# Key and query projections as three fp16 products, and two of six causal masks selected by GpSimd after the exponential

### Which function is being tuned?

```python
xn = _layernorm(x)                                   # x: 32 sequences x 256 tokens x 128, fp32
q = (xn @ wq).reshape(32, 256, 2, 4, 128)            # 8 heads in 2 groups of 4
k_lat = (xn @ wk_down).reshape(32, 256, 2, 32)       # latent of 32 per group
v_lat = (xn @ wv_down).reshape(32, 256, 2, 32)
k, v = k_lat @ wk_up, v_lat @ wv_up                  # per group
scores = where(causal, q . k * 128 ** -0.5, min)
s = (softmax(scores) @ v).reshape(32, 256, 1024) @ wo
g = silu(ffn(xn))                                    # one of 8 experts, chosen for each sequence
out = x + s * g
```

### Which lines change?

The normalized, transposed rows are kept as two fp16 parts (leading part by ScalarE, remainder by GpSimd, a new instruction per sequence in the first loop) in the memory of the fp32 rows. The weights `wkd` and `A` are cut into two fp16 parts once, by VectorE. Each key or query product becomes three fp16 products that accumulate in the same bank: leading by leading, leading weight by the rows' remainder, the weight's remainder by leading. For the shifted tiles 2 and 5 the mask is no longer added by a matmul; after the exponential GpSimd selects, in place in `probs`, the elements that the causal mask keeps and writes 0 elsewhere (`cut`), and the cast of these tiles waits for it. Tiles 0, 1, 3 and 4 keep their mask matmul.

```diff
--- before.py
+++ after.py
@@ -57,17 +57,20 @@
             return ctx.enter_context(nc.semaphore(name))
 
 
-        xnT_all = sb("xnT_all", [128, B, T])
+        x_store = sb("x_store", [128, B * T])
+        xnT_parts = x_store[:, :].bitcast(f16).rearrange("p (b i t) -> p b i t", b=B, i=2)
         gate_all = sb("gate_all", [128, B, TB, D])
         v_all = sb("v_all", [128, B, TB, G, VP], f16)
         A = sb("A", [128, H * L])
         wkd = sb("wkd", [128, G * L])
+        A_parts = sb("A_parts", [128, 2, H * L], f16)
+        wkd_parts = sb("wkd_parts", [128, 2, G * L], f16)
         wvd = sb("wvd", [128, G * L])
         U = sb("U", [128, G, D])
         ident = sb("ident", [128, 128])
         identb = sb("identb", [128, 128], bf16)
         causal = sb("causal", [128, R, 128], bf16)
-        causal_t = sb("causal_t", [128, R, 128], bf16)
+        causal_t = sb("causal_t", [128, 2, 128], bf16)
         ones_row = sb("ones_row", [1, 128])
         ones_all = sb("ones_all", [G * L, 128])
         k_max = sb("k_max", [G * L, 1])
...
@@ -433,6 +436,13 @@
                     if b >= CYC:
                         pool.wait_ge(xn_ok, b + o - CYC + 1)
                     nc.gpsimd.tensor_tensor(rstd[:, c, :], var_eps[:, b % 2, :], neg_half[:, :], ALU.pow).then_inc(rstd_ok, 1)
+                b = s - 3
+                if live(b, looped):
+                    made = count(pool, b + o + 1, looped)
+                    pool.wait_ge(pool_const, 2)
+                    pool.wait_ge(xT_kept, made)
+                    own = xnT_parts[:, bass.ds(b + o, 1), :, :].rearrange("p o i t -> p (o i) t")
+                    nc.gpsimd.tensor_tensor(own[:, 1, :], xT[:, b % 2, :], own[:, 0, :], ALU.subtract).then_inc(xT_rest, 1)
                 b = s - 4
                 if live(b, looped):
                     c = b % CYC
@@ -447,6 +457,14 @@
             run(pool, step1, LAGS1, FIRST1, left=LEFT)
 
             def step2(s, o, w, looped):
+                def cut(b, t):
+                    made = count(pool, PU * (b + o) + t + 1, looped)
+                    pool.wait_ge(pool_const, 2)
+                    pool.wait_ge(exp_ok, made)
+                    tile = probs[:, t, :].rearrange("p (h q) -> p h q", h=R)
+                    nc.gpsimd.affine_select(out=tile, in_=tile, compare_op=ALU.is_ge, fill=0.0, base=0,
+                                            pattern=[[0, R], [1, 128]], channel_multiplier=-1).then_inc(causal_ok, 1)
+
                 def remainder(b, t):
                     if vector_takes_all(b, looped):
                         return
@@ -460,6 +478,7 @@
                 if live(s - 5, looped):
                     remainder(s - 5, 1)
                     remainder(s - 5, 2)
+                    cut(s - 5, 5)
                 b = s - 7
                 if live(b, looped):
                     pool.wait_ge(sg_ok, b + o + 1)
@@ -470,6 +489,9 @@
                 if live(s - 5, looped):
                     remainder(s - 5, PU - 2)
                     remainder(s - 5, PU - 1)
+                if live(s - 4, looped):
+                    cut(s - 4, 2)
+
             join(step1, step2)
             run(pool, step2, LAGS2, FIRST2, begun=BEGUN)
 
@@ -499,7 +521,7 @@
                         for q in (tab_cp, 7), (A_cp, 1), (U_cp, 1), (wvd_ok, 1), (selT_ps, 1):
                             act.wait_ge(*q)
                     act.wait_ge(xT_ok, b + o + 1)
-                    nc.scalar.copy(xnT_all[:, bass.ds(b + o, 1), :].rearrange("p o t -> p (o t)"), xT[:, b % 2, :]).then_inc(xT_kept, 1)
+                    nc.scalar.copy(xnT_parts[:, bass.ds(b + o, 1), 0, :].rearrange("p o t -> p (o t)"), xT[:, b % 2, :]).then_inc(xT_kept, 1)
                     act.wait_ge(v_ps, b + o + 1)
                     nc.scalar.copy(v_all[:, bass.ds(b + o, 1), :, :, 0:L].rearrange("p o j g l -> p (o j) g l"),
                                    bank[(1, 7)[b % 2]][:, 0:TB * G * L].rearrange("p (j g l) -> p j g l", j=TB, g=G)).then_inc(v_hi_ok, 1)
@@ -535,7 +557,10 @@
                 def leading(b, t):
                     if b >= 2:
                         act.wait_ge(pv_ps, H * TB * (b + o - 1))
-                    act.wait_ge(exp_ok, PU * (b + o) + t + 1)
+                    if t % 3 == 2:
+                        act.wait_ge(causal_ok, 2 * (b + o) + t // 3 + 1)
+                    else:
+                        act.wait_ge(exp_ok, PU * (b + o) + t + 1)
                     nc.scalar.copy(p_hi[:, b % 2, t, :], probs[:, t, :]).then_inc(p_hi_ok, 1)
 
                 if live(s - 5, looped):
@@ -632,6 +657,7 @@
                     if b >= 2:
                         dve.wait_ge(h_ps, b + o - 1)
                         dve.wait_ge(xT_kept, b + o - 1)
+                        dve.wait_ge(xT_rest, b + o - 1)
                     nc.vector.tensor_copy(xT[:, b % 2, :], bank[(0, 6)[b % 2]][:, 0:T]).then_inc(xT_ok, 1)
                 b = s - 3
                 if live(b, looped):
@@ -727,6 +753,10 @@
                 dve.wait_ge(kq_dve, 4)
                 dve.wait_ge(A_cp, 1)
                 nc.vector.tensor_tensor(wkd[:, :], wkd[:, :], k_norm[:, 1, :], ALU.mult).then_inc(kq_dve, 1)
+                dve.wait_ge(kq_dve, 5)
+                nc.vector.tensor_copy(wkd_parts[:, 0, :], wkd[:, :]).then_inc(parts_step, 1)
+                dve.wait_ge(parts_step, 1)
+                nc.vector.tensor_tensor(wkd_parts[:, 1, :], wkd[:, :], wkd_parts[:, 0, :], ALU.subtract).then_inc(parts_step, 1)
                 by_head = A[:, :].rearrange("p (g r l) -> p g r l", g=G, r=R)
                 nc.vector.tensor_tensor(by_head, by_head,
                                         k_norm[:, 0, :].rearrange("p (g l) -> p g l", g=G)[:, :, None, :].to_broadcast([128, G, R, L]),
@@ -754,6 +784,10 @@
                 for g in range(G):
                     last = nc.vector.tensor_scalar(A[:, 128 * g:128 * g + 128], A[:, 128 * g:128 * g + 128], s_unit[:, 1, g:g + 1], None, ALU.mult)
                 last.then_inc(kq_dve, 1)
+                dve.wait_ge(kq_dve, 13)
+                nc.vector.tensor_copy(A_parts[:, 0, :], A[:, :]).then_inc(parts_step, 1)
+                dve.wait_ge(parts_step, 3)
+                nc.vector.tensor_tensor(A_parts[:, 1, :], A[:, :], A_parts[:, 0, :], ALU.subtract).then_inc(parts_step, 1)
 
             for s in range(3, FIRST1):
                 step1(s, 0, 0, False)
@@ -978,8 +1012,13 @@
             run(pe, step1, LAGS1, FIRST1, begun=FIRST1, left=LEFT)
 
             def step2(s, o, w, looped):
-                def xnT(b):
-                    return xnT_all[:, bass.ds(b + o, 1), :].rearrange("p o t -> p (o t)")
+                def xnT(b, i):
+                    return xnT_parts[:, bass.ds(b + o, 1), i, :].rearrange("p o t -> p (o t)")
+
+                def products(at, weights, columns, b):
+                    mm(at, weights[:, 0, columns], xnT(b, 0), start=True, stop=False)
+                    mm(at, weights[:, 0, columns], xnT(b, 1), start=False, stop=False)
+                    return mm(at, weights[:, 1, columns], xnT(b, 0), start=False, stop=True)
 
                 def keys(b):
                     made = count(pe, b + o + 1, looped)
@@ -990,7 +1029,7 @@
                         pe.wait_ge(k_lo_ok, b)
                     else:
                         pe.wait_ge(xT_ok, B)
-                    mm(k_bank(b, looped)[0:G * L, 0:T], wkd[:, :], xnT(b), start=True, stop=True).then_inc(k_ps, 1)
+                    products(k_bank(b, looped)[0:G * L, 0:T], wkd_parts, slice(0, G * L), b).then_inc(k_ps, 1)
 
                 def queries(b):
                     if b >= 4:
@@ -999,9 +1038,10 @@
                         pe.wait_ge(q_lo_ok, b)
                     else:
                         pe.wait_ge(xT_kept, B - 1)
-                        pe.wait_ge(kq_dve, KQ_STEPS)
+                        pe.wait_ge(xT_rest, B - 1)
+                        pe.wait_ge(parts_step, 4)
                     for g in range(G):
-                        last = mm(bank[0][:, T * g:T * g + T], A[:, 128 * g:128 * g + 128], xnT(b), start=True, stop=True)
+                        last = products(bank[0][:, T * g:T * g + T], A_parts, slice(128 * g, 128 * g + 128), b)
                     last.then_inc(q_ps, 1)
 
                 def transposed(b):
@@ -1063,11 +1103,10 @@
                     keys = k_stack[0:KM, g, k_buf(b), 128 * kb:128 * kb + 128]
                     if kb == 0:
                         mm(at[:, :], keys, q_stack[0:KM, 2 * part:2 * part + 2, c, g, :], start=True, stop=False)
-                        mm(at[:, :].rearrange("p (h q) -> p h q", h=2)[:, :, 0:128], identb[:, :], causal_t[:, 0:2, :],
+                        mm(at[:, :].rearrange("p (h q) -> p h q", h=2)[:, :, 0:128], identb[:, :], causal_t[:, :, :],
                            start=False, stop=True).then_inc(st_ps, 1)
                     else:
-                        mm(at[:, :], keys, q_stack[0:KM, :, c, g, 128:256], start=True, stop=False)
```

(13 more changed lines are left out.)

### Where does the old version spend its time?

The page is one execution under the profiler, slowest core; times in us unless marked ns, Lnnn a source line. Parts: engine busy times, 40 slices in busy tenths (PEclk is TensorE's granted clock), DMA queues, the critical chain, the costliest instruction groups (busy, mean ns, idle before and its releaser), DMA issues. The chain is left out here.

```text
span 456.8 us, 14807 instructions
## 1 busy us (share of the span) xinstructions
PE 417.2 (91%) x4677; PEld 326.6 (71%) x4740; DVE 334.9 (73%) x853; ACT 331.5 (73%) x686; POOL 245.0 (54%) x299
## 2 busy tenths in 40 slices
PE   3888899999978899999999999999999999998874
PEld 2677788888854577777777777777777777776653
DVE  4064998888666678877878678886887768887773
ACT  2223466666642889889988898988998899987791
POOL 4023466666500456765667656775566656675512
PEclk9996999999997999999999999999999999999989
DMA  4704444444232232343333432324223242343011
GB/s 139 205 24 156 141 158 171 162 162 177 100 81 71 59 93 58 82 110 83 89 85 76 113 92 69 92 70 117 86 69 97 71 121 76 73 111 80 26 48 47
DMA packets 49399, 45.00 MB, mean 99 GB/s; under 512 B 5923, under 2 KB 38484, under 8 KB 49364
## 3 DMA queue, kind: packets, MB, share of 16 engines
q1 hardware_dynamic: 49364, 44.55, 34.0%
HBM read 11.80 MB, written 4.19 MB: 35 GB/s over the span
## 5 line engine op out<-in xcount | busy, mean ns | idle before, releaser
L458 POOL TENSOR_TENSOR big<-big 128x512 f16<-128x512 f32 x120 | 160.4, 1349 | 120.3 <-ACT big L539 117.3
L533 ACT ACTIVATE big<-bank,s_unit 128x512 f32<-128x512 f32 x192 | 131.4, 687 | 36.5 <-PE bank L1066 24.1
L782 DVE TENSOR_REDUCE neg_max<-bank 128x2 f32<-128x512 f32 (+1 forms) x192 | 130.0, 680 | 12.4 <-PE bank L1040 9.8
L539 ACT CAST big<-big 128x512 f16<-128x512 f32 x192 | 114.0, 613 | 0.0
L1038 PE MATMUL bank<-k_stack,q_stack 96*128 96x128 f16 (+1 forms) x512 | 74.9, 249 | 8.7 <-DVE neg_max L782 5.4
L1090 PEld LDWEIGHTS bank<-v_w,big 128*128 128x128 f16 x768 | 60.8, 96 | 10.9 <-issue 1.9
L1090 PE MATMUL bank<-v_w,big 128*128 128x33 f16 x768 | 65.3, 178 | 2.6 <-DVE big L775 2.6
L1092 PE MATMUL bank<-v_w,big 128*128 128x33 f16 x768 | 65.1, 177 | 0.0
L1091 PE MATMUL bank<-v_w,big 128*128 128x32 f16 x768 | 65.1, 177 | 0.0
L1091 PEld LDWEIGHTS bank<-v_w,big 128*128 128x128 f16 x768 | 59.5, 96 | 0.9
L775 DVE TENSOR_TENSOR big<-big 128x512 f16<-128x512 f32 x72 | 59.7, 838 | 0.3 <-ACT big L539 0.3
(11 more groups left out here) (152 smaller groups left out, 786.3 us busy)
## 6 DMA issues: line engine op xcount, KB each, us to landing
big<-big SPq DMA_DIRECT2D x32, 321.0 KB, 2.5
q_stack<-q_hi SPq DMA_DIRECT2D x64, 128.0 KB, 2.6
x_in<-L_attn_x SPq DMA_DIRECT2D x32, 128.0 KB, 2.2
q_stack<-q_lo SPq DMA_DIRECT2D x64, 64.0 KB, 2.2
x_in<-L_attn_x SPq DMA_DIRECT2D x16, 256.0 KB, 3.0
out<-zth SPq DMA_DIRECT2D x16, 256.0 KB, 3.1
v_w<-v_all SPq DMA_DIRECT2D x16, 132.0 KB, 2.1
k_stack<-k_parts SPq DMA_DIRECT2D x30, 64.0 KB, 2.1
```

What stands on the lines that cost most here:

```text
L458: nc.gpsimd.tensor_tensor(p_lo[:, b % 2, t, :], probs[:, t, :], p_hi[:, b % 2, t, :], ALU.subtract).then_inc(lo_rest, 1)
L533: nc.scalar.activation(probs[:, t, :], bank[4 + t % 2][:, :], ACT.Exp, scale=s_unit[:, 0, t // 3:t // 3 + 1]).then_inc(exp_ok, 1)
L539: nc.scalar.copy(p_hi[:, b % 2, t, :], probs[:, t, :]).then_inc(p_hi_ok, 1)
L782: nc.vector.tensor_reduce(neg_max[:, b % 2, blk, R * g + heads.start:R * g + heads.stop], bank[2 + u % 2][:, :].rearrange("p (h k) -> p h ...
```

### How fast was the old version?

| | before |
|---|---|
| time, median of 3 runs | 456.65 us (455.79 to 458.24) |
| the profiled execution's own time | 458.94 us |
| its span in the profile | 456.8 us |
| PE / PE weight loads, busy | 417.2 us (91%) / 326.6 us (71%) |
| DVE / ACT / POOL, busy | 334.9 (73%) / 331.5 (73%) / 245.0 us (54%) |
| busy in 100 us of the second loop (240 to 340): PE, DVE, ACT, POOL | 98.57, 77.72, 87.95, 63.45 us |
| granted TensorE clock in that stretch | 1.00 |
| start of the query products in two stages that follow each other | 284.74 and 294.13 us |

### What was expected?

TensorE was taken to bound the second loop at 9.39 us a stage; relieved by 0.75 us to 8.64, it would yield to a GpSimd loop of 8.85. Saving 0.54 us over some 29 stages, 16 us, gave 441 us (433 to 450).

### Did it help?

Change in run time: +2.9%.

The changed kernel takes 470.44 us (470.12 to 472.07, 4 runs) against 457.44 us before: a ratio of 1.029, 95% interval 1.024 to 1.034. It is slower by 13 us, where the forecast was 16 us faster.

What follows compares the result with a forecast made beforehand.

Steps and rivals of the forecast that it cites:

- not its bound: First loop: GpSimd gets 0.7 us more per sequence, which was taken not to bound that loop.
- the sum: Second loop: 0.75 us off TensorE's stage, but a GpSimd loop of 8.85 us sets it; 16 us over some 29 stages.
- What TensorE was relieved of: Second loop, per stage: two query products and one key product save 0.33 us, two masks 0.42; in all 0.75 us.
- The price of a select: Second loop, GpSimd: two selects of about 0.65 us each, if fp32 costs what bf16 did.
- these savings: Second loop: 0.75 us less on TensorE per stage, for a TensorE stage of 8.64 us.
- ring through GpSimd: Second loop, tile 4's exponential to the next: remainders, select, residual addition, weighted products, scores, shifted tile, latency; 8.85 us with handovers.
- the 0.54 forecast: Second loop: the stage falls from 9.39 to 8.85 us, 0.54 us less.
- a select of twice the price: Second loop: tile 5's cast and weighted products wait 0.8 us longer, stage grows about 0.3 us, 466 us; chance of slower 0.08.

### Why was the prediction wrong?

The forecast was 441 us (433 to 450), by a second loop whose stage falls from 9.39 to 8.85 us. The kernel took 470.4 us.

**The main cause: a new instruction inside a ring of the first loop.** The forecast gave the first loop 0.7 us more of GpSimd per sequence and called it "not its bound". That step failed, and it alone made the kernel slower. GpSimd was indeed only 64% busy there (38.21 of the 60 us from 60 to 120 us), but it sat in a ring with VectorE: gate addition, variance, GpSimd's root, GpSimd's bias addition, next gate addition. The remainder of the rows was placed between the root and the bias addition and lengthened the stage from 2.77 to 3.39 us; the second loop began 16.7 us later. With this one instruction moved behind the bias addition, the stage was 2.75 us again and the kernel took 456.2 us, 14 us less, for the same work on GpSimd.

The shares of busy time had pointed the other way: in the same 60 us TensorE was 58.98 us busy. The Trainium skill says in Trainium Kernel Development and Optimization, section Performance Expectations, that matmul busy time is a bad metric of how close a kernel is to roofline, because matmuls are pipelined. This trace agrees that it is a bad metric: at 98% "busy", the stage followed a ring of other engines, and after the change TensorE was busy 47.63 us in the same 60.

**The second loop gained 2.5 us, not 16.** Of the steps of the sum:

- What TensorE was relieved of was right: two query products take 0.65 us instead of 0.86, and a mask's 0.21 us is gone. The price of a select, 0.63 us where nothing holds it up, was right too.
- The forecast let these savings shorten the stage until a ring through GpSimd would set it. That failed: much of them ended in TensorE's wait for VectorE's row maxima, which the sum did not have. The queries stand ahead of scores that wait for these maxima. With the fp16 projections alone (all masks by matmul) the wait there grew by 0.21 us, all that the queries saved; the stage fell by 0.13 us, the second loop began 2 us later, and the kernel took 456.7 us. With the selects alone (projections in fp32) it took 451.5 us, half of what the masks freed. Between 170 and 430 us TensorE's weight loads for the scores idled 9.8 us for the maxima before the change, 15.2 with the projections alone, 14.2 with the selects alone and 22.5 with both. Their rows (busy us, mean ns, idle before), before and after:

```profile
L1038 PEld LDWEIGHTS bank<-k_stack,q_stack 96*128 96x128 f16 x440 | 31.9, 97 | 16.0 <-DVE neg_max L782 9.8 <-issue 0.8
...
L1078 PEld LDWEIGHTS bank<-k_stack,q_stack 96*128 96x128 f16 x445 | 32.2, 97 | 26.2 <-DVE neg_max L816 22.5 <-issue 1.4 <-DMA q_stack<-q_lo 0.4
```

- The ring through GpSimd was reckoned at 8.85 us (its terms add up to 8.63, put at about 8.7, and handovers). Three stages of four took 9.05 us. That this ring sets them is not shown, and one measurement speaks against it: with VectorE's remainder reading one operand, GpSimd's four remainders of a stage took 4.68 us instead of 5.44, and these stages fell by only 0.11 us. The nearness of the two numbers is no proof.
- What the sum also did not have: VectorE's remainder (128x512, fp32 less fp16, two operands in the memory) and GpSimd's instructions hold each other up. In every fourth stage VectorE's first remainder started 0.05 us behind one of GpSimd's: its 0.68 us became 1.65, the select's 0.63 became 1.09, TensorE waited 1.22 us for the maxima, and the stage took 10.28 us. That took back 0.71 of the 1.01 us that the other three had gained. With VectorE's instruction reading one operand the fourth stage fell to 9.20 us, the mean stage from 9.36 to 9.00, and the kernel, with the first loop mended, from 456.2 to 444.1 us. In the kernel before, the same edit took 0.06 us off the mean stage, so the selects, together with the projections, brought most of this cost in. With one operand in both kernels the change is worth 0.38 us in the mean stage (9.38 to 9.00), of the 0.54 forecast.

The Trainium skill, SBUF — State Buffer, section Who interferes with whom, says that a VectorE instruction with two inputs in the SBUF contends with a GpSimd instruction that reads it, and that the port pair which the two engines share is an exclusive lock. The trace agrees, with 1.65 us against 0.68 and 1.09 against 0.63. By the rows the late one waits out what is left of the other: VectorE's remainder ended 1.70 to 1.72 us after GpSimd's start, whether it started 0.05 or 0.93 us behind it.

The strongest rival that the forecast named, a select of twice the price, did not come about; the time it gave, 466 us, was near for another reason.

**What stays open.** Why the first remainder meets GpSimd's start on one stage in four was not tried. Four stages are one turn of the program's loop, and the fourth is 0.18 us longer before the change too; a shift of VectorE's remainder against GpSimd's by some tenths was not run. Nor was it tried why the last five stages took 52.5 us with both parts and the first loop mended, where the kernel before took 47.4; the mean granted clock was 0.84 for some 30 us of them, and 1.00 before. The one-operand edit in the kernel before saved 5 to 7 us, more than its steady stages explain; its profile was ahead by 3.4 us at the first gate addition already.

### What carries over to other kernels?

Before an instruction is put on an engine that looks half idle, follow one stage round: which instruction of that engine does another wait for, and does the wait come back to the engine itself? Put new work behind the instruction that the ring waits for, not ahead of it; here that was worth 14 us for the same work. And where VectorE reads two tiles from the SBUF while GpSimd reads there too, look at the spread of the instruction's durations, not at its mean alone.

### What did the hardware show that was not expected?

One VectorE instruction (128x512, fp32 less fp16) took between 0.68 and 1.66 us in the changed kernel, by how long before it one of GpSimd's had started: it ended 1.70 to 1.72 us after that start in all 235 cases, in the profiles of five kernels, that started 0.05 to 1.0 us behind one. As a reduction over one operand it took 0.67 to 0.69 us in all 72 cases. The hold works both ways: GpSimd's own subtraction of that shape fell from 1.33 to 1.16 us in the mean when VectorE read one operand. The mean of VectorE's group before, 0.85 us between 170 and 430 us, was already above the 0.68 that it takes alone, and the forecast had not used it.
